# Graph network stack: the first convolution's weights applied after the adjacency product, a quarter at a time

## The diff under test

The third layernorm now splits its own output into `xh` and `xl`. The product takes these directly, and a quarter of it, when complete, is copied by ScalarE to `hT` and multiplied by the weights in fp32 into another PSUM bank (`weighted0`), from which VectorE scales it. The weight product of quarter q-1 is issued behind the last matmuls of quarter q, that of quarter 3 behind them all. The transposes of the third layernorm, `hT2` and `y0` are gone. The fillers ahead of the product are 3, not 5.

```diff
@@ -33,7 +33,8 @@
 CLAMP = 9.0109139
 ROUND = 1.5 * 2.0 ** 23
 GL = [0, 1, 2, 3, 2, 1, 0]
-SPLIT = (1, 3)
+SPLIT = (1, 2, 3)
+SCALED = (1, 3)
 
 
 def ln_units(s):
@@ -303,13 +304,11 @@
             if g in (1, 2, 3):
                 bk.plan(f"rowsum{g}", 1)
             for c in range(2 if g == 6 else q):
-                if g == 0:
-
-                    bk.plan("hT2", 1, [bk.bank("out1", c)], first=c)
-                    bk.plan("y0", 1, [bk.bank("out1", c)], first=c)
-                else:
+                if g:
                     bk.plan(f"y{g}", 1, first=c)
             bk.plan(f"conv{g}", q, accs)
+            if g == 0:
+                bk.plan("weighted0", 4)
             if 0 < g < 6:
                 for n in range(q * TL[GL[g]]):
                     for kind, *i in between(g, n):
@@ -378,7 +377,7 @@
             "ln_r": [(s, len(ln_units(s))) for s in range(4)], "ln_h": [(s, 8) for s in (1, 2, 3)],
             "ln_h_act": [(s, 16 if s == 0 else 8) for s in range(4)],
             "x_hi": [(s, len(ln_units(s))) for s in SPLIT], "x_lo": [(s, len(ln_units(s))) for s in SPLIT],
-            "y_hi": [(0, 4), (6, 8)], "z": [(g, QL[GL[g]]) for g in convs],
+            "y_hi": [(6, 8)], "z": [(g, QL[GL[g]]) for g in convs],
             "bn_mv": [(g, 1) for g in convs], "bn_std": [(g, 1) for g in convs],
             "bn_par": [(g, 1) for g in convs], "bn": [(g, QL[GL[g]]) for g in convs],
             "vals": [(l, 1) for l in levels], "rank_diag": [(l, TL[l]) for l in up],
@@ -723,7 +722,7 @@
                     nc.gpsimd.affine_select(out=block, in_=block, compare_op=ALU.is_gt, fill=0.0,
                                             base=0, pattern=[[1, P]], channel_multiplier=-1).then_inc(sem("masked"), 1)
 
-            bk.wait_read(pool, "y0", 3)
+            pool.wait_ge(*at("x_lo", 2, 4))
             upper_triangle(0)
             mask_own_blocks(0)
             bk.wait_read(pool, "perm0")
@@ -806,8 +805,8 @@
                 cs = slice(a, b)
                 act.wait_ge(*at("ln_mv", s, b))
                 nc.scalar.activation(lnp[:, 0, cs], mv[:, cs, 1], ACT.Sqrt,
-                                     bias=eps[:, 2:3] if s in SPLIT else eps[:, 0:1],
-                                     scale=1.0 / (S * S) if s in SPLIT else 1.0).then_inc(sem("ln_std"), 1)
+                                     bias=eps[:, 2:3] if s in SCALED else eps[:, 0:1],
+                                     scale=1.0 / (S * S) if s in SCALED else 1.0).then_inc(sem("ln_std"), 1)
 
             def normal(s, u):
                 a, b = ln_units(s)[u]
@@ -967,14 +966,9 @@
             degree_root(0)
             hT_out("hT1", 1.0 / S)
             product_out("prod1")
-            def first_y(c):
-
-                hT_out("hT2", 1.0, [c])
-                bk.wait_full(act, "y0", c)
-                nc.scalar.activation(xh[:, 4 * c:4 * c + 4, :], aux("y0", c).rearrange("p (a b) -> p a b", a=4),
-                                     ACT.Copy).then_inc(sem("y_hi"), 1)
-
-            layernorm(2, first_y)
+            layernorm(2)
+            for q in range(4):
+                copy_out("conv0", q, hT[:, q * 512:(q + 1) * 512], ps[:, q, :])
             conv(0)
             pooling(0)
             act.wait_ge(*at("cmp", 0, 16))
@@ -1115,8 +1109,10 @@
                     if s == 3 and u or s == 1 and u > 1:
                         low(u - 1)
                     normal(s, u)
+                    if s == 2:
+                        low(u)
                     behind(u)
-                if s in SPLIT:
+                if s in SCALED:
                     low(len(ln_units(s)) - 1)
 
             def turned_low(it, q):
@@ -1235,12 +1231,7 @@
                 dve.wait_ge(sem("x_out1"), q + 1)
 
             dve.wait_ge(sem("dny"), 1)
-            def first_y_low(c):
-                dve.wait_ge(*at("y_hi", 0, c + 1))
-                bk.read(V.tensor_tensor(xl[:, 4 * c:4 * c + 4, :], aux("y0", c).rearrange("p (a b) -> p a b", a=4),
-                                        xh[:, 4 * c:4 * c + 4, :], ALU.subtract), "y0", c)
-
-            layernorm(2, add_sage, first_y_low)
+            layernorm(2, add_sage)
 
             def conv(g, stage_dn):
                 l, w = GL[g], CW[GL[g]]
@@ -1282,11 +1273,12 @@
                         bk.wait_read(dve, stage_dn, q)
                     else:
                         dve.wait_ge(sem(stage_dn), 16)
-                    bk.wait_full(dve, f"conv{g}", q)
+                    stage = f"conv{g}" if g else "weighted0"
+                    bk.wait_full(dve, stage, q)
                     sl = slice(q * w, (q + 1) * w)
                     z = z_of(g)[:, sl]
-                    bk.read(V.tensor_tensor(z, ps[:, q, 0:w], dn_row[l][:, sl], ALU.mult), f"conv{g}", q)
-                    bk.wait_read(dve, f"conv{g}", q)
+                    bk.read(V.tensor_tensor(z, aux(stage, q)[:, 0:w], dn_row[l][:, sl], ALU.mult), stage, q)
+                    bk.wait_read(dve, stage, q)
                     if g == 6:
                         dve.wait_ge(sem("skip_scaled"), q + 1)
                         V.scalar_tensor_tensor(z, z, cols[:, g:g + 1], res0[:, sl], ALU.add, ALU.add)\
@@ -1599,7 +1591,8 @@
                                        diag[:, 0:len(chunk_tiles(l, q)), :].rearrange("p a b -> p (a b)"),
                                        start=True, stop=True), stage, q)
 
-            def product(stage, ready, passes, ahead=lambda c, part: None, hooks={}, halves=None):
+            def product(stage, ready, passes, ahead=lambda c, part: None, hooks={}, halves=None,
+                        behind=lambda q: None):
 
 
 
@@ -1659,6 +1652,9 @@
                     for k in range(12, 15):
                         step(k, pairs, only=[q])
                     step(15, pairs, stop=True, only=[q])
+                    if q:
+                        behind(q - 1)
+                behind(3)
 
             both = [(0, xh), (0, xl), (1, xh)]
 
@@ -1754,20 +1750,19 @@
                                        start=True, stop=True)
                     bk.filled(ins, f"y{g}", q)
 
-                def y_ahead(c, part):
-                    if g == 0 and part == 0:
-                        h_transposed_chunk(2, c)
-                    elif part == (1 if g == 0 else 0):
-                        y(c)
-
                 if g == 6:
                     kept_product(y)
                     return
                 if l == 0:
-                    for part in range(2):
-                        y_ahead(0, part)
-                    idle_product("conv0", 0, 5)
-                    product("conv0", lambda c: bk.wait_read(pe, "y0", c), [(lambda: None, both)], y_ahead)
+                    idle_product("conv0", 0, 3)
+
+                    def weighted(q):
+                        bk.wait_read(pe, "conv0", q)
+                        bk.wait_free(pe, "weighted0", q)
+                        bk.filled(T.matmul(aux("weighted0", q), cw[:, 0, :], hT[:, q * 512:(q + 1) * 512],
+                                           start=True, stop=True), "weighted0", q)
+
+                    product("conv0", x_ready(2), [(lambda: None, both)], behind=weighted)
                     return
                 if g in (1, 2, 3):
                     row_sums(l)
@@ -1883,7 +1878,7 @@
                 for q in range(QL[l + 1]):
                     transposes(f"xs{l}", q, lambda i: scratch(l)[3][:, 4 * q + i, :], len(chunk_tiles(l + 1, q)))
 
-            conv(0, lambda q: bk.wait_read(pe, "hT2", q))
+            conv(0, None)
             pooling(0)
 
             def sel_l0(rt):
```

## The computation

```python
h = relu(layernorm(x)); x = x + L0(h, adj)          # message pass, adj.T @ h
h = relu(layernorm(x)); x = x + L1(h, adj, W, b)    # adj @ h, dense layer
h = relu(layernorm(x)); x = x + L2(h, adj, ...)     # graph U-Net, three pooling levels
h = relu(layernorm(x)); x = x + L3(h, adj, weight)  # adj @ h, dense layer

# the convolution of L2, the first one on 2048 nodes and 128 features
def _gcn(x, A, W, b):
    Ah = A + 2.0 * eye(n)
    dn = where(Ah.sum(axis=1) > 0, rsqrt(Ah.sum(axis=1)), 0.0)
    An = dn[:, None] * Ah * dn[None, :]
    return An @ (x @ W) + b
# first step of L2:
x = _bn(relu(_gcn(x, adj, conv_w[0], conv_b[0])), bn_g[0], bn_b[0])
# then top-k pooling by score = tanh(x @ p / norm(p))
```

## Baseline

| | |
|---|---|
| time, median of 3 runs | 713.38 us (712.5 to 713.84) |
| the profiled execution, its time | 715.29 us |
| its span | 713.5 us |
| mean granted TensorE clock | 0.985 |
| PE busy | 681.5 us (96%) |
| DVE busy | 252.0 us (35%) |
| ACT busy | 211.5 us (30%) |
| POOL busy | 168.8 us (24%) |
| chain that ended last | PE 81%; DVE 7%; ACT 6%; DMA 4% |

### One profiled run, no edit

The page is one execution under the profiler, slowest core; times in us unless marked ns, Lnnn a source line. Parts: engine busy times, 40 slices in busy tenths (PEclk is TensorE's granted clock), DMA queues, the critical chain, the costliest instruction groups (busy, mean ns, idle before and its releaser), DMA issues.

```text
span 713.5 us, 9724 instructions
## 1 busy us (share of the span) xinstructions
PE 681.5 (96%) x3517; PEld 369.7 (52%) x3517; DVE 252.0 (35%) x666; ACT 211.5 (30%) x418; POOL 168.8 (24%) x156
## 2 busy tenths in 40 slices
PE   8999999999998989999999999988999889999998
PEld 4565564465544656544444446545545444444445
DVE  4767776042469534100000001124212334254601
ACT  3876542122117734101000002325204341022401
POOL 2999920000104417221001000003400361000000
PEclk9999999999999999999999998899999999999999
DMA  9565369779980772596455013494573599097702
GB/s 326 191 229 178 117 254 404 285 237 353 335 79 2 270 320 89 119 246 172 93 137 147 29 30 134 154 333 159 201 259 111 179 375 381 1 383 277 283 1 59
DMA packets 90389, 141.48 MB, mean 198 GB/s; under 512 B 44152, under 2 KB 69648, under 8 KB 86512
## 3 DMA queue, kind: packets, MB, share of 16 engines
q1 hardware_dynamic: 82416, 109.65, 47.6%
q0 software_dynamic: 7936, 31.34, 12.2%
HBM read 103.44 MB, written 48.01 MB: 212 GB/s over the span
## 4 chain that ended last, share of the span: by engine, by line
PE 81%; DVE 7%; ACT 6%; DMA 4%; issue 2%; POOL 1%; SPq 0%; DVEq 0%; ACTq 0%; POOLq 0%
PE ps L1919 23%; PE ps L1612 17%; PE ps L1569 7%; PE ps L1502 5%; PE ps L1804 5%; PE ps L2003 4%; PE ps L1565 3%; PE ps L1735 3%; PE ps L1509 3%; PE ps L1753 2%; ACT mid L943 1%; DMA a_rows<-big 1%; PE ps L1527 1%; PE ps L1836 1%; DMA x_nat<-in_x 1%
## 5 line engine op out<-in xcount | busy, mean ns | idle before, releaser
L1919 PE MATMUL ps<-big 128*128 (+1 forms) x768 | 168.4, 382 | 2.6 <-DVE big L1400 2.6
L1612 PE MATMUL ps<-big,mid 128*128 128x512 f16 (+1 forms) x576 | 126.6, 379 | 1.7 <-DVE mid L1105 0.6
L1919 PEld LDWEIGHTS ps<-big 128*128 (+1 forms) x768 | 75.4, 98 | 93.3 <-issue 5.0
L1612 PEld LDWEIGHTS ps<-big,mid 128*128 128x128 f16 (+1 forms) x576 | 56.2, 98 | 68.0 <-issue 3.1
L802 ACT ACTIVATE mid<-ps 128x512 f32<-128x512 f32 (+2 forms) x41 | 22.9, 589 | 213.5 <-PE ps L1919 140.6
L1126 DVE SCALAR_TENSOR_TENSOR big<-ps,big 128x512 f16<-128x512 f32 x64 | 41.9, 686 | 22.7 <-ACT big L840 22.4
L1569 PE MATMUL ps<-mid 128*128 128x512 f32 x96 | 49.1, 594 | 0.0
L1509 PE MATMUL ps<-ident,ones 128*128 128x512 f16 x169 | 43.4, 397 | 3.5 <-POOL mid L654 2.5
L1527 PE MATMUL ps<-big 128*128 128x512 f16 x192 | 45.4, 379 | 0.0
L684 POOL TENSOR_TENSOR mid<-mid 128x2048 f32<-128x2048 f32 x10 | 45.3, 4528 | 0.0
L1424 DVE TENSOR_TENSOR mid<-mid 128x1024 f32<-128x1024 f32 (+1 forms) x6 | 6.8, 1137 | 105.1 <-POOL mid L704 105.1
(11 more groups left out here) (217 smaller groups left out, 791.7 us busy)
## 6 DMA issues: line engine op xcount, KB each, us to landing
big<-adjT_part SPq DMA_DIRECT2D x16, 2048.0 KB, 13.0
adjT_part<-big SPq DMA_DIRECT2D x8, 2048.0 KB, 22.5
mid<-in_adj SPq DMA_DIRECT2D x12, 1024.0 KB, 4.9
res<-in_adj SPq DMA_DIRECT2D x4, 1024.0 KB, 4.8
a1T_rows<-mid SPq DMA_DIRECT2D x8, 512.0 KB, 2.7
a_rows<-big SPq DMA_DIRECT2D x8, 512.0 KB, 3.0
mid<-row_scale_rows SPq DMA_DIRECT2D x2, 1024.0 KB, 7.6
x_nat<-in_x SPq DMA_DIRECT2D x4, 256.0 KB, 7.6
```

The source lines that it names most:

```text
L1612: ins = T.matmul(ps[:, q, :], xx[:, k, :], atp[j][:, k, q * 512:(q + 1) * 512], start=start and n == 0, stop=stop and n == len(pairs) - 1, ...
L1919: ins = T.matmul(ps[:, bk.bank(f"sel0_{c}_{half}"), :], sel_b[c % 3][jb][:, k, :], sel_l[jl][:, k, half * 512:(half + 1) * 512], start=sta ...
```

## Expected

The prediction took the kernel to be bound by TensorE where the change acts. Its terms, -2.6 - 4.0 + 0.9 + 2.5, gave -3.2 us; it forecast 710.0 us, range 708.6 to 711.4.

## On the chip

The edit saved 0.54% of the run time.

The changed kernel took 708.12 us (705.22 to 713.07, 7 runs); the kernel before, the three runs named ahead among them, 713.37 us (708.94 to 713.93, 7 runs). The two medians differ by 5.2 us. The estimated ratio of the two kernels is 0.9946 with a 95% interval of 0.9920 to 0.9971, a gain of 3.8 us (2.1 to 5.7); it is not the quotient of the medians. The forecast was 710.0 us, 3.4 us under 713.38.

The account below looks back on a forecast made before the run.

Parts of the forecast that it names:

- The start: Ahead of the first convolution's product: with transposes, a copy and weight products gone, the product starts near 154.4, 2.6 us sooner.
- The work removed from the product: Inside the first convolution's product: three times 0.45 us of transposes plus 0.89 us of weight products go, 4.0 us less.
- The work added to the product: Inside the product: two of four new 128x512 fp32 products, at 0.49 us each, add 0.9 us.
- The tail: After the product: the third quarter's scaling no longer runs beneath the fourth quarter's matmuls, so the tail grows 2.5 us.
- the fillers behind the product: Behind the product: the 20 fillers (4.32 us) still end before the normalised output, so they cost nothing.
- The sum: At the ranking: all terms together give -3.2 us, which a serial chain should carry whole to the end.
- The rival: First chunk: shorter filler halves the TensorE clock, 48 matmuls take 10.4 us more, kernel 720.5 us; held unlikely.

## Review

### Why the prediction was right, and which term was off

**The main cause.** The kernel became faster because the chain through the first convolution lost more TensorE work and more handovers (an engine waiting for another's result) than the new order adds: 2.89 us at the start, 3.98 us inside the product, against 1.72 us of weight products inside it and 2.70 us of longer tail, -2.45 us in all. Three measurements bear it out. With the product's removed transposes and small products put back as work that nobody reads, the kernel took 713.03 us where the changed one took 708.87 and the kernel before 711.81. With the weight products left out it took 704.91 us. And over 28 runs of before and 11 of after, the changed kernel is 2.5 us (plus or minus 0.8) faster at equal granted clock. The 2.89 us at the start have no run of their own; they are read from the traces, in which the stretch from the first add to the product took 9.07 us in both traces of the old order and 6.17 or 6.18 us in all four of the new.

**The start was forecast 2.6 us shorter and was 2.89.** Transposes, a copy, weight products, a high copy and a subtraction used to stand between the normalised features and the product; a high copy and a subtraction are left. The forecast put the normalised features at 153.12 us, because the transposes issued then did not wait for them. The features had in fact been waiting for TensorE, which was still in the dense layer. ScalarE's timeline in the kernel before has the end of the normalisation at 151.60 + 0.88 = 152.48 us, 0.64 us ahead of the transposes:

```profile
151.60 0.88 ACT L816 ACTIVATE mid<-x_nat,lnp 128x128 f32<-128x128 f32 x2 [0.64 <-DVE lnp L1092]
```

An instruction that didn't wait gives only an upper bound on when its data were ready. In the other direction, the forecast put the start at 153.12 + 0.61 + 0.69 = 154.4 us and so left nothing for the handovers; in the changed kernel the copy, the subtraction and the handovers took 152.68 - 151.10 = 1.58 us and not 1.30.

**The work removed from the product was forecast at 4.0 us, and was 3.98.** Three chunks had 0.44 us of transposes and 0.89 us of weight products each, on an engine that had no idle time between them. The chain of the kernel before shows the first of the transposes inside the product:

```profile
162.31 0.44 PE ps L1502 x4
```

In the changed kernel the product is bound by TensorE alone: VectorE had the fourth chunk ready at 170.4 us (169.67 + 0.69), while TensorE, at 48 matmuls of 0.217 us a chunk, could need it only at about 184 us.

**The work added to the product was forecast at 0.9 us, and was 1.72: this term was mis-sized.** The prediction took 0.49 us for a 128x512 fp32 product from the score products' row, four instructions in 1.95 us (two such products would be 0.98 us, not the 0.9 that it wrote). Those four were two products: the code multiplies once per quarter, and the trace shows each such fp32 product as two matmul instructions. The same reading was at hand beside it, where four products in the code were eight instructions in the trace. A 128x512 fp32 product took 0.86 us, against 0.217 us for an fp16 matmul of that size (41.60 us for 192): four times as much. The Trainium skill, "FP8 and Floating Point Precision", under TensorE Precision Notes, says that true fp32 takes four passes through the array. The trace agrees: 0.86 / 0.217 = 3.96; that each of the two instructions shown holds two passes is inferred from their equal share, not shown.

**The tail was forecast 2.5 us longer and was 2.70.** The reason given was right: the third quarter's scaling no longer hides under the fourth quarter's matmuls, and VectorE then does two quarters in a row (196.96 to 198.82 to 200.78, 1.86 and 1.96 us). The same mis-sizing acts here: the third quarter's weight product takes 0.86 us rather than half a microsecond. In part this was made up by VectorE's quarter, 1.86 us where the forecast took 1.97. In all, 0.86 us of weight product, 0.10 us of handover and 1.86 us of VectorE make 2.82 us before the fourth quarter starts, where it used to start after 0.11 us. The fourth weight product costs nothing; it is done while VectorE is at the third quarter. With the weight products left out the tail is 3.45 us, as before.

**That the fillers behind the product would cost nothing held.** TensorE ended them and still waited 1.12 us for the normalised output. The shift then reached the first selection product whole: it began 258.92 - 254.98 = 3.94 us earlier, against 1.40 + 2.45 = 3.85 us, the later start of the stretch in the kernel before and the ledger. That it is carried from there to the end rests on the times at equal clock, 2.5 us (plus or minus 0.8).

**The sum was forecast at -3.2 us; the traces hold -2.45.** Of the 0.75 us between them, the weight products inside the product are 0.8, the longer tail 0.2, and the start gave 0.3 back. That two errors ran against each other is luck, and so is part of the forecast time: 713.38 less 3.2 us is 710.2, not 710.0. The whole times can't tell the forecast from the ledger: the first comparison, over 7 runs of each, showed -3.8 us and the second, over 28 and 11, showed -2.7, and both intervals contain -2.45 as well as -3.2. Of the 7.1 us between the first two traces, 4.6 arose outside the stretch that the change touches.

**The rival, a clock that falls in the first chunk because the filler is shorter, did not come about.** The granted clock was 1.00 from 147 to 207 us in the changed kernel, with 0.31 us of idle time ahead of the product. In the kernel with the work put back, which reaches the product in the same way and with the same short filler, the first 24 matmuls took 5.34 us, as they did before.

### What to carry to other kernels

When features are multiplied by weights and by an adjacency, the place of the small product can be chosen: ahead of the large one it is cut into chunks with transposes in TensorE's queue, behind it a quarter costs one fp32 product but undoes part of the overlap of the last quarters. Price both ends, and count for each product in the code how many instructions the trace shows before dividing a group's time by its count. Where single executions spread by 1% with the granted clock, a gain of half a per cent is read from the touched stretch between two fixed instructions, and the whole-kernel times are compared at equal clock.

### What the runs showed of the hardware

- The granted clock drops at several places of this one-core kernel, in stretches that differ between the traces, and the mean clock of the kernel before went from 0.985 to 0.995 over 28 executions. Behind a TensorE wait of 2.51 or 2.52 us it stayed full, and behind waits of 2.52, 2.54 and 2.61 us in other executions it fell, with 24 matmuls in 7.03 or 6.86 us and not 5.34. Slices at 0.50 are the lower of the two levels, 1.2 GHz.
- The Trainium skill, "TensorE: Matmul & The Clock Gate", says in its part on what is actually happening that the point at which the clock rises, once matmuls begin, depends on where in a free-running window the first of them lands. Waits of one length with both outcomes don't speak against a like dependence for a fall, but no run here tests it.
- The clock also fell while TensorE had no idle time. In the kernel before it went down at 98 us, behind 24 fp32 matmuls with an output of one column each (128x1) that TensorE issued one behind the other. In the four traces of kernels with the new order it stayed full behind the same 24. First the matmuls, then the slices around the fall:

```profile
96.17 2.95 PE L1580 MATMUL ps<-ones,mid 128*128 128x1 f32 x24
```

```profile
96.00:98.00 2.00, 2.00 (x20) 1.00 1.02 389
98.00:100.00 2.00, 2.00 (x14) 0.63 1.02 406
100.00:102.00 2.00, 2.00 (x11) 0.51 1.02 397
```

- A drop is not paid in full where something else waits next. The drop behind the first selection wait cost 7.03 - 5.34 = 1.69 us on TensorE, but from the start of those matmuls to the next group of selection transposes it was 9.03 us with the drop (before) and 7.83 without (changed kernel), 1.20 us apart. In the latter ScalarE waited for a store of features, issued at 235.04 us and 26.27 us long, as its timeline in the changed kernel shows:

```profile
261.33 2.06 ACT L989 ACTIVATE big<-ps 128x512 f16<-128x512 f32 x4 [8.08 <-DMA features<-mid]
```
